# Queries and keys normalised and transposed by half heads, attention following its projection by one period and three blocks

### What does this kernel compute?

```python
# attention on layernorm(x)
proj = x @ w_qkv                      # q, k, v; 16 heads of 128
q, k = apply_rope(q), apply_rope(k)
q = layernorm(q, ln_scale, ln_bias)   # over the 128 of a head
k = layernorm(k, ln_scale, ln_bias)
a = einsum('bhnd,bhmd->bhnm', q, k) ** 4
a = tril(a)
out = einsum('bhnm,bhmd->bhnd', a / sum(a, -1), v)
attn = out @ w_out
# the layer
x = x + layernorm(attn)
bw = where(weight >= 0, 1, -1) * mean(abs(weight), row)
x = x + layernorm(layernorm(x) @ bw.T + bias)
```

### Which lines change?

The statistics, the normalisation, the transposes and the gain of a head are done for its first and its second 1024 rows apart, each with semaphores of its own. A table (`normal_steps`) says in which block of which period each of these stands: the first half of head p in blocks 8 to 14 of the head's own period p, the rest in blocks 0 to 7 of the next one. The attention of all heads is one stream of steps, whose place `progress(g)` gives over the blocks g (16 to a period): from block 25 on at 7 heads per 106 blocks, from block 131 on at one head per 16. There is one period without projection, of up to 20 blocks, where there were two. In the last heads other units' second squares are VectorE's, and the loads and stores of the second weight and of the output weights stand in other blocks.

```diff
--- before.py
+++ after.py
@@ -75,7 +75,8 @@
 
 def squared_by_vector(h, u):
 
-    return u % 4 != 0 if h == H - 1 else h == H - 2 and u % 2 == 1
+    k = u % 40
+    return h == H - 1 and (k % 2 == 1 if k < 12 else k % 4 != 0)
 
 
 def attention_steps(h):
@@ -103,52 +104,89 @@
             done += 1
 
 
+def progress(g):
+
+
+    return (g - 25) * 7 / 106 if g < 131 else (g - 19) / 16
+
+
+def normal_steps(p, m):
+
+
+    late = p - 1
+    if p == 1:
+        plan = {0: [("stats", 0, 0), ("norm", 0, 0, 4)], 1: [("norm", 0, 4, 8)],
+                2: [("final", 0, 0)], 3: [("stats", 0, 1), ("norm", 0, 8, 12)],
+                4: [("norm", 0, 12, 16)], 5: [("final", 0, 1)], 6: [("gain", 0, 0)],
+                8: [("gain", 0, 1)]}
+    elif p < H:
+        plan = {0: [("stats", late, 1)], 1: [("gain", late, 0), ("norm", late, 8, 10)],
+                2: [("norm", late, 10, 12)], 3: [("norm", late, 12, 14)],
+                4: [("norm", late, 14, 16)], 5: [("final", late, 1)], 7: [("gain", late, 1)]}
+    else:
+        plan = {0: [("gain", late, 0), ("stats", late, 1), ("norm", late, 8, 12)],
+                1: [("norm", late, 12, 16), ("final", late, 1)], 7: [("gain", late, 1)]}
+    if p < H:
+        for k, place in enumerate((8, 9, 10, 11, 12, 13, 14)):
+            first, end = min(8, 2 * k - 2), min(8, 2 * k)
+            if k == 0:
+                plan[place] = plan.get(place, []) + [("stats", p, 0)]
+            elif first < end:
+                plan[place] = [("norm", p, first, end)]
+            elif place == 14:
+                plan[place] = [("final", p, 0)]
+    for one in plan.get(m, []):
+        if one[0] == "norm":
+            for block in range(one[2], one[3]):
+                yield ("norm", one[1], block, 0)
+        else:
+            yield one + (0,)
+
+
 def steps():
 
 
 
-    for p in range(1, H + 2):
-        ua = list(attention_steps(p - 2)) if p >= 2 else []
-        total = sum(weight for weight, _ in ua)
-        done, ia, normed = 0.0, 0, 0
-        if 1 <= p <= H:
-            yield ("stats", p - 1, 0, 0)
-        for m in range(MC):
-            if 1 <= p <= H:
-                while normed < min(MC, (m + 1) * (16 / 13 if p < H else 4)):
-                    yield ("norm", p - 1, normed, 0)
-                    normed += 1
-                if m == (12 if p < H else 3):
-                    yield ("final", p - 1, 0, 0)
-                if m == (15 if p < H else 8):
-                    yield ("gain", p - 1, 0, 0)
+    stream = []
+    for h in range(H):
+        one = list(attention_steps(h))
+        total = sum(weight for weight, _ in one)
+        stream += [(weight / total, step) for weight, step in one]
+    done, at = 0.0, 0
+    yield ("fwload", 0, 0, 0)
+    yield ("fwload", 1, 0, 0)
+    for p in range(1, H + 1):
+        for m in range(MC if p < H else MC + 4):
+            yield from normal_steps(p, m)
             for q in range(4):
                 if p < H:
                     yield ("qkv", p, m, q)
-                while ia < len(ua) and done <= total * (4 * m + q + 1) / 64:
-                    done += ua[ia][0]
-                    yield ua[ia][1]
-                    ia += 1
-            if m == 1 and 1 <= p and p + 1 < H:
+                while at < len(stream) and done < progress(16 * p + m + (q + 1) / 4) - 1e-6:
+                    done += stream[at][0]
+                    yield stream[at][1]
+                    at += 1
+            if m == 1 and p + 1 < H:
                 yield ("wload", p + 1, 0, 0)
-            if m == 2 and p == 1:
-                yield ("fwload", 0, 0, 0)
-            if m == 8 and 1 <= p <= H:
-                yield ("fwsign", p - 1, 0, 0)
-            if m == 4 and 1 <= p < H:
-                yield ("fwload", p, 0, 0)
+            if m == 6 and p == 1:
+                yield ("fwsign", 0, 0, 0)
+                yield ("fwstore", 0, 0, 0)
+            if p < H:
+                if m == 4 and p + 1 < H:
+                    yield ("fwload", p + 1, 0, 0)
+                if m == 14:
+                    yield ("fwsign", p, 0, 0)
+                if m == 15:
+                    yield ("fwstore", p, 0, 0)
             if p == H - 1 and 1 <= m <= 11:
                 yield ("wout", m - 1, 0, 0)
-            if p == H + 1 and m in (4, 9):
+            if p == H and m == 8:
+                for kc in range(11, KC):
+                    yield ("wout", kc, 0, 0)
+            if p == H and m in (4, 9):
                 yield ("alpha", m // 5, 0, 0)
-            if m == 14 and 1 <= p <= H:
-                yield ("fwstore", p - 1, 0, 0)
-        while ia < len(ua):
-            yield ua[ia][1]
-            ia += 1
-        if p == H - 1:
-            for m in range(11, MC):
-                yield ("wout", m, 0, 0)
+    while at < len(stream):
+        yield stream[at][1]
+        at += 1
 
 
 def build_nc():
@@ -283,7 +321,8 @@
         d_id = sem("d_id")
         d_x = [sem(f"d_x{i}") for i in range(5)]
         d_w = [sem(f"d_w{i}") for i in range(2)]
-        d_qk = [sem(f"d_qk{k}") for k in range(2)]
+
+        d_qk = [[sem(f"d_qk{k}_{i}") for i in range(2)] for k in range(2)]
         d_at = [sem(f"d_at{i}") for i in range(2)]
         d_as = [sem(f"d_as{i}") for i in range(2)]
         d_fw = [sem(f"d_fw{i}") for i in range(2)]
@@ -327,7 +366,8 @@
         def stage_a_over(w):
             w.wait_ge(pvd, 640)
             w.wait_ge(oh, 256)
-            w.wait_ge(d_qk[1], 256)
+            w.wait_ge(d_qk[1][0], 256)
+            w.wait_ge(d_qk[1][1], 256)
             w.wait_ge(ala, 16)
             w.wait_ge(d_as[0], 128)
             w.wait_ge(d_as[1], 176)
@@ -384,7 +424,7 @@
                     i, j = a, b
                     par, u = h % 2, unit(h, i, j)
                     s0 = 512 - width(i, j)
-                    w.wait_ge(qf, 2 * (h + 1))
+                    w.wait_ge(qf, 4 * h + (2 if i < 2 else 4))
                     w.wait_ge(s2, u - 3)
                     t.matmul(PS[u % 4][:, 0:512 - s0],
                              KFM[par][:, j * 128:(j + 1) * 128],
@@ -486,7 +526,7 @@
                 v.tensor_tensor(QR[:, m * 256:(m + 1) * 256], T1[b][:], T2[b][:],
                                 AOT.add).then_inc(qr, 1)
                 w.wait_ge(qr, n + 1)
-                w.wait_ge(hst, 7 * h)
+                w.wait_ge(hst, 7 * (2 * h - 1 + m // 8))
                 for k in range(2):
                     col = 2 * m + k
                     o = m * 256 + k * 128
@@ -530,35 +570,39 @@
                 elif kind == "stats":
 
 
-                    w.wait_ge(qst, 32 * (h + 1))
-                    me, ve, mo, vo = (AP(QST, k, [[192, 128], [6, 32]]) for k in (1, 2, 4, 5))
-                    v.tensor_tensor(SMA[:], me, mo, AOT.add).then_inc(hst, 1)
-                    v.tensor_tensor(SMB[:], me, mo, AOT.subtract).then_inc(hst, 1)
-                    v.tensor_tensor(SMC[:], ve, vo, AOT.add).then_inc(hst, 1)
-                    w.wait_ge(hst, 7 * h + 2)
-                    v.tensor_tensor(SMB[:], SMB[:], SMB[:], AOT.mult).then_inc(hst, 1)
-                    v.tensor_scalar(MEANS[:], SMA[:], 0.5, None, AOT.mult,
+                    base, cols = 7 * (2 * h + a), slice(16 * a, 16 * a + 16)
+                    w.wait_ge(qst, 32 * h + 16 * (a + 1))
+                    me, ve, mo, vo = (AP(QST, 96 * a + k, [[192, 128], [6, 16]])
+                                      for k in (1, 2, 4, 5))
+                    v.tensor_tensor(SMA[:, cols], me, mo, AOT.add).then_inc(hst, 1)
+                    v.tensor_tensor(SMB[:, cols], me, mo, AOT.subtract).then_inc(hst, 1)
+                    v.tensor_tensor(SMC[:, cols], ve, vo, AOT.add).then_inc(hst, 1)
+                    w.wait_ge(hst, base + 2)
+                    v.tensor_tensor(SMB[:, cols], SMB[:, cols], SMB[:, cols],
+                                    AOT.mult).then_inc(hst, 1)
+                    v.tensor_scalar(MEANS[:, cols], SMA[:, cols], 0.5, None, AOT.mult,
                                     AOT.bypass).then_inc(hst, 1)
-                    w.wait_ge(hst, 7 * h + 4)
-                    v.scalar_tensor_tensor(SMC[:], SMB[:], 32.0, SMC[:], AOT.mult,
-                                           AOT.add).then_inc(hst, 1)
-                    w.wait_ge(hsd, h + 1)
-                    v.reciprocal(RQ[:], SMB[:]).then_inc(hst, 1)
+                    w.wait_ge(hst, base + 4)
+                    v.scalar_tensor_tensor(SMC[:, cols], SMB[:, cols], 32.0, SMC[:, cols],
+                                           AOT.mult, AOT.add).then_inc(hst, 1)
+                    w.wait_ge(hsd, 2 * h + a + 1)
+                    v.reciprocal(RQ[:, cols], SMB[:, cols]).then_inc(hst, 1)
                 elif kind == "norm":
-                    m = a
-                    w.wait_ge(hst, 7 * h + 7)
+                    m, half = a, a // 8
+                    w.wait_ge(hst, 7 * (2 * h + half + 1))
                     for k in range(2):
                         col = 2 * m + k
```

(22 more changed lines are left out.)

### Where does the old version spend its time?

How to read it: one execution, slowest core, us unless ns; L and a number is a source line. 1 busy time by engine, 2 the same in 40 slices (tenths; PEclk the granted TensorE clock), 3 DMA queues, 4 the chain that set the end, 5 groups by cost and what they waited for, 6 DMA issues and landing times.

```text
span 1570.6 us, 31190 instructions; the slowest of 8 cores (1560.2 to 1570.6 us)
## 1 busy us (share of the span) xinstructions
PE 1410.1 (90%) x9224; PEld 808.0 (51%) x9224; DVE 1109.0 (71%) x2991; ACT 821.1 (52%) x1663; POOL 206.1 (13%) x375
## 2 busy tenths in 40 slices
PE   2678999999999999999999999757799999999994
PEld 1445656656656656656656656434344444444441
DVE  4868877778778778778778778744556665666654
ACT  3760677777767767767767777664011211112122
POOL 1000111211221221111212213211000000000000
PEclk9999999999999999999999999768899999999997
DMA  9634334534533623624615628835824243343211
GB/s 251 211 81 83 68 73 71 89 66 64 101 61 62 109 51 66 115 47 70 113 39 80 103 47 141 149 80 135 255 62 135 81 148 94 113 129 102 84 43 80
DMA packets 185459, 155.17 MB, mean 99 GB/s; under 512 B 168496, under 2 KB 168496, under 8 KB 176976
## 3 DMA queue, kind: packets, MB, share of 16 engines
q0 software_dynamic: 15984, 90.78, 25.6%
q1 hardware_dynamic: 169312, 62.40, 18.1%
HBM read 132.19 MB, written 29.36 MB: 103 GB/s over the span
## 4 chain that ended last, share of the span: by engine, by line
PE 69%; DVE 12%; issue 7%; DMA 5%; ACT 4%; SPq 1%; POOL 0%; ACTq 0%; DVEq 0%; POOLq 0%
PE P L355 31%; PE P L431 14%; PE P L445 14%; PE P L389 5%; PE P L406 5%; ACT XB L719 2%; DMA AFM<-xb 2%; DVE T L476 2%; DMA AFM<-OUTH 2%; DVE T L479 1%; DVE XB L589 1%; DVE QR L486 1%; DMA KFM<-QN 1%; ACT LNXT L689 1%; DVE QST L493 1%
## 5 line engine op out<-in xcount | busy, mean ns | idle before, releaser
L355 PE MATMUL P<-WH,LNXT 128*128 128x384 bf16 x4096 | 760.6, 327 | 47.9 <-ACT LNXT L689 27.1
L355 PEld LDWEIGHTS P<-WH,LNXT 128*128 128x128 bf16 x4096 | 395.6, 98 | 315.0 <-issue 65.5
L719 ACT ACTIVATE XB<-P 128x512 bf16<-128x512 f32 (+3 forms) x640 | 330.4, 522 | 26.2 <-PE P L389 18.7
L724 ACT ACTIVATE S4B<-XB 128x512 bf16<-128x512 bf16 (+3 forms) x375 | 217.8, 581 | 54.0 <-ACT XB L719 1.7
L431 PE MATMUL P<-LNXT,WH 128*128 128x512 bf16 x1024 | 229.7, 386 | 13.3 <-DVE QR L620 9.0
L389 PE MATMUL P<-QFM,KFM 128*128 128x512 bf16 (+3 forms) x640 | 226.6, 361 | 3.1 <-ACT XB L719 1.9
L445 PE MATMUL P<-SW,L2F 128*128 128x512 fp8e4 x1024 | 223.3, 379 | 0.0
L476 DVE TENSOR_TENSOR T<-P,CS 128x256 f32<-128x256 f32 x256 | 107.6, 420 | 114.0 <-PE P L355 113.0
L431 PEld LDWEIGHTS P<-LNXT,WH 128*128 128x128 bf16 x1024 | 101.6, 99 | 138.9 <-issue 22.5
L774 POOL TENSOR_TENSOR S4B<-S4B,TRI 128x128 bf16<-128x128 bf16 x160 | 80.4, 504 | 689.0 <-ACT S4B L724 680.5
L445 PEld LDWEIGHTS P<-SW,L2F 128*128 128x128 bf16 x1024 | 100.0, 98 | 121.0
(11 more groups left out here) (100 smaller groups left out, 1029.1 us busy)
## 6 DMA issues: line engine op xcount, KB each, us to landing
WH<-wqkv POOLq DMA_DIRECT2D x16, 1536.0 KB, 15.7
X<-xb POOLq DMA_DIRECT2D x9, 1024.0 KB, 5.4
out<-X POOLq DMA_DIRECT2D x9, 1024.0 KB, 4.6
XB<-fwt POOLq DMA_DIRECT2D x16, 512.0 KB, 8.8
LNXT<-wout POOLq DMA_DIRECT2D x16, 512.0 KB, 12.0
attn_sc<-AFM SPq DMA_DIRECT2D x15, 512.0 KB, 4.5
XB<-xb SPq DMA_DIRECT2D x7, 1024.0 KB, 7.1
out<-QR POOLq DMA_DIRECT2D x7, 1024.0 KB, 4.7
```

Of the source, the lines that this page charges most:

```text
L355: mm = t.matmul(PQ[m % 2][:, 0:384], LNXT[:, m * E + kc * 128:m * E + (kc + 1) * 128], WH[par][:, kc * 384:(kc + 1) * 384], start=(kc == 0 ...
L719: s.activation(S2B[u % 4][:, 0:nj], PS[u % 4][:, 0:nj], ACTF.Square).then_inc(s2, 1)
L724: s.activation(S4B[u % 8][:, 0:nj], S2B[u % 4][:, 0:nj], ACTF.Square).then_inc(s4, 1)
```

### What were the times without the change?

| | before |
|---|---|
| time, median of 3 runs | 1570.09 us (1568.87 to 1575.7) |
| time of the profiled execution | 1572.12 us |
| its span, slowest of 8 cores | 1570.6 us (1560.2 to 1570.6) |
| TensorE busy | 1410.1 us (90%) |
| VectorE busy | 1109.0 us (71%) |
| ScalarE busy | 821.1 us (52%) |
| GpSimd busy | 206.1 us (13%) |
| DMA, mean over the span | 99 GB/s |

### What did the forecast say?

TensorE was to pace the periods shared by projection and attention; ScalarE, VectorE and transposes the two heads behind. Terms -31.7, +14.0, -3 and +5 us sum to -16 us: 1554 us, 8 times in 10 within 1538 to 1576.

### What happened to the run time?

Change in run time: +6.2%.

| | before | after |
|---|---|---|
| time | 1570.55 us, median of 4 runs (1568.87 to 1575.7) | 1692.47 us, median of 4 runs (1664.68 to 1754.72) |
| ratio to before | | 1.0622, 95% interval 1.0558 to 1.0687 |
| span of the profiled execution, slowest core | 1570.6 us | 1672.2 us |
| TensorE busy | 1410.1 us | 1439.1 us |
| VectorE busy | 1109.0 us | 1125.0 us |

The changed kernel is 6.2% slower, where 1% faster was forecast. In two of its four runs the cores of one die had a lower clock (1711.18 and 1754.72 us); the ratio and all that follows rest on the other two, 1673.75 us and 1664.68 us.

A forecast was written before the change was run, and what follows sets the result against it.

The forecast's parts named there:

- the term of +5 us in all: Second halves' work: a second round of statistics and an earlier deadline for the transposes cost about +5 us in all.
- The way to the other side: Second half's transposes behind a spill and store land 3 us late in fourteen periods: about 1596 us; slower by over 0.5%: 0.16.
- The stretch behind the last projected block: After period 15: 0.81 head leaves the stretch without projection, where a head costs 39.1 us: -31.7 us.
- 14.0 us for 0.81 head of attention: Periods shared with projection: the 0.81 head returns there at 17.2 us a head, +14.0 us.
- less 3 in period 1: Period 1: some 7 us are free on TensorE, but VectorE has more to do; counted as -3 us.

### Why was the prediction wrong?

**The main cause of the 6.2%.** The second half of a head's queries and keys is transposed in block 5 of a period and needed in block 7, and these transposes came late: between 476 and 1114 us TensorE waited 71.5 us for the gain behind them (VectorE's multiply and add, without which the scores cannot start). They came late for two reasons, both of transposes beside loads. From period 6 on a head's spill (its output transposed, then stored) stood ahead of them on SyncE's queue, which waits for the spill's landing; that landing, 4.3 us without loads beside it, took up to 21.8 us from period 8 on, because the projection's weights were then being loaded. In period 15 the output weights' loads delayed the half's own transposes: the keys' took 14.81 us to land in the changed kernel, and 37.39 us with the spill moved out of the way. With the spill moved behind these transposes alone the kernel took 1623.83 us, with the loads of the projection's and the second weight moved away alone 1612.98 us, with both 1608.7 us, and with both and without the loads of the output weights 1578.55 us. The kernel before, without the loads of the output weights too, took 1568.52 us; the changed one is then 0.6% slower. So some 5.6 of the 6.2 points are this contention.

**The step that failed** is the term of +5 us in all for "a second round of statistics and an earlier deadline for the transposes". The profiled execution of the changed kernel took 1672.2 us, that with spill and loads moved and the output weights left out 1576.1 us. Of these 96 us 64 lie in periods 2 to 14 and 20 in period 15, where the late transposes held TensorE: 84 us where 5 stood. The other 12 lie behind period 15, up to the output projection, where the last spills landed beside the output weights' loads (the kernel before pays 7 us for them in that stretch); what lies ahead of and behind these stretches differs by 2 us each way. The way to the other side that the prediction named, a spill and its store just ahead of the second half's transposes, is the one that came. It was priced at 3 us in each of fourteen periods (1596 us), and all ways of being slower together got a chance of 0.16. In periods 2 to 5 the spill still stood behind these transposes and cost them nothing; from period 8 on the price was too low, because the 4.3 us of the spill were read as a property of the transpose. They were a property of its place: in the kernel before, the spill went out 5.9 us ahead of a load of weights and landed before it.

**Even without contention there was no gain.** Compare the kernel before and the changed one with spill and loads moved, both without the output weights: 1568.52 and 1578.55 us. In the first the last projected block comes to VectorE at 999.5 us and the output projection starts at 1083.74 us, in the second at 1041.3 and 1092.45 us:

```profile
L470 DVE TENSOR_TENSOR T<-P,CS x256: 360/424/426, 34.1 to 999.5; 128x256 f32<-128x256 f32 x128
```
```profile
L517 DVE TENSOR_TENSOR T<-P,CS x256: 359/420/426, 33.3 to 1041.3; 128x256 f32<-128x256 f32 x128
```

The stretch behind the last projected block was to lose 31.7 us; it lost 33 (84.2 to 51.2 us). This term was right. The shared periods were to gain 14.0 us for 0.81 head of attention, less 3 in period 1, plus 5: 16 us in all. They gained 42. Period 1 was to give 3 us back and gave none: its last block was taken up at 174.99 us against 161.79 in the kernel before, 13.2 us later where its 0.46 head is worth 7.9. The periods behind it took the other 28.6 us, of which their 0.35 head is worth 6; so where 5 stood, some 23 us are left even here. TensorE's waits for the gain make 11.1 of them (eight waits of at most 1.7 us). What the remaining time consists of was not separated; candidates in the rows are the statistics' square roots, for which VectorE waited 28 times instead of 13 (14.1 and 6.7 us), and the clock, which was granted at 0.97 in several of these periods: a period at full clock took 61.1 us, the ones at 0.97 took 63 and 63.8, and the kernel before 59.9.

**What fell as a rival.** That two blocks are too short a time, or that two rounds of statistics overload VectorE, would have kept all the runs above 1650 us; period 3 of the changed kernel takes 60 us with the same halves and the same deadline. That the loads alone, without a spill ahead, make the half's transposes too late in every period fell with the moved spill: in periods 7 to 14 TensorE then waited 12.6 us, where it had waited 52.4. That the queue's order alone does it fell with the moved loads, where the order stayed and the spill held the queue for 5 us. That the output weights' loads cost period 15 its time is shown by leaving them out: it fell from 86.2 to 63.5 us, and the keys' halves landed in 4.9 us at most.

The Trainium skill says on its page "DMA: Bandwidth & Descriptors", in the section "Issuing engines are not separate DMA queues", that transfers started by different engines end up on the same 16 DMA engines and interleave there. The traces agree: a transpose issued by SyncE landed in 4.3 us with no load beside it and in 21.8 us beside loads issued by GpSimd. That the DMA engines, and nothing else on the way, are what the two share is not shown by a run.

Not tried: where in this order the output weights could be loaded without hurting. They are needed by the output projection, and the place that they go to is free only as period 15 goes on.

### What carries over to other kernels?

A transfer's time to landing belongs to its place in the schedule: before work is moved, look at which loads will then run beside its transfers, and at which wait stands ahead of them on the issuing queue. When a long wait on a queue (here for the landing between a transpose and its store) comes to stand ahead of a transfer with a near deadline, move the patient one behind the urgent one; where two causes hurt only together, as here up to period 14, either cure takes back most. When work moves, look also at what it pushes back on the other queues: here a mask moved ahead of a load on GpSimd's queue, and the load fell beside the spill. An overlap that shortens the end by some 30 us is worth nothing when the fifteen periods ahead of it grow by 42 us, of which only 14 are the work that moved.

### What did the runs show of the hardware that was not expected?

- Beside loads a transpose not only lands late, its issue takes long too: SyncE was held 22.00 us by one issue of a spill in period 15 with the spill moved (1.32 us by the quickest whole spill of that run), and 16.28 us by the queries' half with the loads moved.

```profile
1017.97 22.00 SPq L898 DMA_TRANSPOSE AFM<-OUTH  x1
```

- The stalls cost more than their length. After TensorE had stood idle from some 581 to 598 us its granted clock was 0.50, the lower of its two levels (1.2 of 2.4 GHz), and eight matmuls of the projection took 2.76 us; with spill and loads moved and no output weights, in a period without such stalls, eight take 1.46 us in the same view. Over the whole kernel TensorE was busy 1439.1 us, in that run 1418.8 us, before 1410.1 us.

- The same loads of output weights cost the kernel before 3.6 us and the changed one, with spill and loads moved, 30 us (1608.7 to 1578.55). The loads are the same; here a transpose with a near deadline ran beside them.
